# Layer 0 attention: the copy of the transposed probabilities moves from VectorE to ScalarE

### What is the reference?

```python
scores = jnp.einsum('bhnqd,bhnkd->bhnqk', qb, kb) * scale
scores = jnp.where(allowed, scores, NEG)
attn = jax.nn.softmax(scores, axis=-1)
out = jnp.einsum('bhnqk,bhnkd->bhnqd', attn, vb)          # local
...
lattn = jax.nn.softmax(lscores, axis=-1)                  # latent
lat_out = jnp.einsum('bhsl,bhld->bhsd', lattn, rv)
remote = lat_out @ rout_w + rout_b
gate = jax.nn.sigmoid(local @ gl_w + remote_h @ gr_w)
mixed = gate * local + (1.0 - gate) * remote_h
return mixed @ out_w + out_b
```

### Which lines change?

VectorE's copy of the transposed probabilities becomes a ScalarE copy. ScalarE computes the exponential of unit 0 first, and then, for each unit u, copies oT of unit u-1, copies the probabilities of u, and computes the exponential of u+1. On VectorE, the maximum of unit u+2 comes ahead of mixing stage 0, and in stages 1 to 4 right behind the instruction that empties psT. A new semaphore, loc_done, tells TensorE that stage 0 has read po; TensorE waits for it before it writes the first upright result of the next tile.

```diff
         scattered = sig("scattered", 16 * NBLK * TOPK)
         dchain = sig("dchain", DCHAIN)
         headchain = sig("headchain", 2, 2)
+        loc_done = sig("loc_done", NBLK)
         alone_p, alone_v, alone_t = sem("alone_p"), sem("alone_v"), sem("alone_t")
...
                             wait(pv_ok, u + 1)
                             ot_ok.raised_by(a.activation(oT[:, u % 2, :], po[:, 0, 0:P], ACT.Copy))
-                        for u in range(NU):
+                        def weights(u):
+
                             k0, nk = span(u)
                             at = 2 * P - nk if nk > LAT else 0
                             wait(max_ok, u + 1)
...
                                 ins = a.activation(pr[:, u % 2, h, at:at + nk], scored(u)[:, h, :], ACT.Exp,
                                                    bias=nmax[:, u % 2, h:h + 1], scale=1.0)
                             exp_ok.raised_by(ins)
-                            if u >= 2 and local(u - 2):
-                                sideways(u - 2)
+
+                        def copy_probs(u):
+
+                            k0, nk = span(u)
+                            wait(tr_ok, u + 1)
+                            if u >= 2:
+                                wait(pv_ok, u - 1)
+                            turned = psT[:, :].rearrange("p (h k q) -> p h k q", h=G, k=2)
+                            if nk == LAT:
+                                ins = a.activation(prT[0:LAT, u % 2, :, 0, :], turned[0:LAT, :, 0, :], ACT.Copy)
+                            elif nk == P:
+                                ins = a.activation(prT[:, u % 2, :, 1, :], turned[:, :, 1, :], ACT.Copy)
+                            else:
+                                ins = a.activation(prT[:, u % 2, :, :, :].rearrange("p h k q -> p (h k q)"), psT[:, :], ACT.Copy)
+                            cp_ok.raised_by(ins)
+
+                        weights(0)
+                        for u in range(NU):
+                            if u >= 1 and local(u - 1):
+                                sideways(u - 1)
+                            copy_probs(u)
                             if u > HG and u % (HG + 1) == 3:
                                 q = u // (HG + 1)
                                 wait(gate_in, q)
                                 gate_ok.raised_by(a.activation(eg[:, :], zg[:, :], ACT.Exp, scale=-1.0))
-                        sideways(NU - 2)
+                            if u + 1 < NU:
+                                weights(u + 1)
                         wait(gate_in, NBLK)
                         gate_ok.raised_by(a.activation(eg[:, :], zg[:, :], ACT.Exp, scale=-1.0))
...
                             tell(v.tensor_reduce(nmax[:, u % 2, :], scored(u), axis=AX.X, op=ALU.max,
                                                  negate=True), max_ok)
-                        def copy_probs(u):
-                            k0, nk = span(u)
-                            wait(tr_ok, u + 1)
-                            if u >= 2:
-                                wait(pv_ok, u - 1)
-                            if nk == LAT:
-                                ins = v.tensor_copy(prT[0:LAT, u % 2, :, 0, :],
-                                                    psT[0:LAT, :].rearrange("p (h k q) -> p h k q", h=G, k=2)[:, :, 0, :])
-                            elif nk == P:
-                                ins = v.tensor_copy(prT[:, u % 2, :, 1, :],
-                                                    psT[:, :].rearrange("p (h k q) -> p h k q", h=G, k=2)[:, :, 1, :])
-                            else:
-                                ins = v.tensor_copy(prT[:, u % 2, :, :, :].rearrange("p h k q -> p (h k q)"), psT[:, :])
-                            tell(ins, cp_ok)
-
                         def post_latent(q):
                             wait(pv_ok, (HG + 1) * (q + 1))
...
                             tell(v.tensor_tensor(lat[:, :, :], l[:, :, 0:HD],
                                                  linv[:, :].unsqueeze(2).to_broadcast([P, LH, HD]), ALU.mult), lat_done)
-                        def post(q, stage):
+                        def post(q, stage, then=None):
                             if stage == 0:
+                                if then is not None:
+                                    maxima(then)
                                 o = po[:, 1, :].rearrange("p (h d) -> p h d", d=VC)
                                 link(v.reciprocal(rinv[:, :], o[:, :, HD]))
                                 if q == 0:
                                     link(v.tensor_scalar(rinv[:, :], rinv[:, :], row_ok[:, 0:1], None, ALU.mult))
-                                link(v.tensor_tensor(loc[:, :, :], o[:, :, 0:HD],
-                                                     rinv[:, :].unsqueeze(2).to_broadcast([P, H, HD]), ALU.mult))
+                                tell(v.tensor_tensor(loc[:, :, :], o[:, :, 0:HD],
+                                                     rinv[:, :].unsqueeze(2).to_broadcast([P, H, HD]), ALU.mult), loc_done)
                             if stage == 1:
                                 wait(post_t, 4 * q + 1)
                                 tell(v.tensor_copy(latT[:, :], psT[0:LAT, 0:P]), post_cp)
+                                if then is not None:
+                                    maxima(then)
                             if stage == 2:
                                 wait(post_t, 4 * q + 2)
                                 tell(v.tensor_tensor(rem[:, :, :].rearrange("p h d -> p (h d)"), psT[:, 0:D], bro[:, :], ALU.add), post_cp)
+                                if then is not None:
+                                    maxima(then)
                                 link(v.tensor_tensor(t1[:, :, :], loc[:, :, :],
                                                      gl[:, :].unsqueeze(1).to_broadcast([P, H, HD]), ALU.mult))
                                 link(v.tensor_tensor(t2[:, :, :], rem[:, :, :],
...
                                 tell(v.tensor_tensor(mix[:, :, :], t1[:, :, :], rem[:, :, :], ALU.add), mix_ok)
                                 wait(post_t, 4 * q + 3)
                                 tell(v.tensor_copy(mixT[:, :, :].rearrange("p t n -> p (t n)"), psT[:, 0:D]), post_cp)
+                                if then is not None:
+                                    maxima(then)
                             if stage == 4:
                                 wait(post_t, 4 * q + 4)
                                 tell(v.tensor_tensor(s0[:, q, :], psT[:, 0:D], bo[:, :], ALU.add), post_cp)
+                                if then is not None:
+                                    maxima(then)
                         maxima(0)
                         maxima(1)
                         for u in range(NU):
-                            copy_probs(u)
                             if u > HG and u % (HG + 1) == 0:
                                 post_latent(u // (HG + 1) - 1)
-                            if u + 2 < NU:
+                            if u > HG:
+                                post(u // (HG + 1) - 1, u % (HG + 1), u + 2 if u + 2 < NU else None)
+                            elif u + 2 < NU:
                                 maxima(u + 2)
-                            if u > HG:
-                                post(u // (HG + 1) - 1, u % (HG + 1))
                         post_latent(NBLK - 1)
                         for stage in range(HG + 1):
                             post(NBLK - 1, stage)
...
                             g_ = u % (HG + 1)
                             wait(ot_ok, turned_up_to(u))
+                            if g_ == 0 and u > HG:
+                                wait(loc_done, u // (HG + 1))
                             o = po[:, 1, :].rearrange("p (t x g n) -> p t x g n", t=2, x=2, g=2)[:, g_ // 2, :, g_ % 2, :]
                             t.matmul(o, oT[:, u % 2, :], ident[:, :], start=True, stop=True, is_transpose=True)
```

More of the change, by code:

```diff
@@ L37 @@
 FAR = 1048576.0
-DCHAIN = 80
+DCHAIN = 76
 TURNS = 4
@@ L603, in _ @@
                         head_latent(b)
-                for s in (xnT_ok, proj_a, exp_ok, ot_ok, gate_ok, gelu_ok, ht_ok, silu_ok, xn2T_ok, esc_ok):
+                for s in (xnT_ok, proj_a, exp_ok, cp_ok, ot_ok, gate_ok, gelu_ok, ht_ok, silu_ok, xn2T_ok, esc_ok):
                     s.whole()
@@ L829, in _ @@
                         tell(v.tensor_copy(slot[:, :, :], slotf[:, :, :]), slot_ok)
-                for s in (var_ok, xn_ok, pooled_ok, proj_v, max_ok, cp_ok, lat_done, gate_in, mix_ok, post_cp,
+                for s in (var_ok, xn_ok, pooled_ok, proj_v, max_ok, loc_done, lat_done, gate_in, mix_ok, post_cp,
                           hvar_ok, ff_ok, x1_ok, var2_ok, xn2_ok, sel_ok, slot_ok, dchain, headchain):
```

### Where does the old version spend its time?

The page is one execution under the profiler, slowest core; times in us unless marked ns, Lnnn a source line. Parts: engine busy times, 40 slices in busy tenths (PEclk is TensorE's granted clock), DMA queues, the critical chain, the costliest instruction groups (busy, mean ns, idle before and its releaser), DMA issues. The chain is left out here.

```text
span 6702.2 us, 90047 instructions
## 1 busy us (share of the span) xinstructions
PE 5412.2 (81%) x28532; PEld 3528.7 (53%) x28696; DVE 5216.7 (78%) x6699; ACT 3384.5 (50%) x5886; POOL 3971.5 (59%) x2171
## 2 busy tenths in 40 slices
PE   5888888888888885887888878788788888878876
PEld 3555555555555552554554555455455555545553
DVE  5566566565665662999999999999999999999984
ACT  2333333333333332666666665665666666666651
POOL 1111111111111111999999999999999999999970
PEclk9999999999999997888888888888888888988887
DMA  2000000000000003324232232322423323232237
GB/s 105 28 23 19 18 22 29 18 17 17 17 17 17 17 17 106 119 81 130 84 124 94 86 124 87 125 90 83 132 84 118 98 89 121 85 125 90 87 121 255
DMA packets 276760, 522.35 MB, mean 78 GB/s; under 512 B 69386, under 2 KB 165008, under 8 KB 274994
## 3 DMA queue, kind: packets, MB, share of 16 engines
q1 hardware_dynamic: 241650, 493.06, 22.2%
q0 software_dynamic: 22560, 10.09, 0.8%
q10 hardware_dynamic: 12064, 13.17, 0.6%
HBM read 444.73 MB, written 107.19 MB: 82 GB/s over the span
## 5 line engine op out<-in xcount | busy, mean ns | idle before, releaser
L1792 POOL TENSOR_TENSOR m_dBu<-m_u,m_BC 128x1024 f32<-128x1024 f32 x1024 | 2483.2, 2537 | 6.9 <-issue 3.5
L1694 ACT ACTIVATE m_psH<-m_dt,m_al 128x512 f32<-128x512 f32 x2048 | 1326.5, 681 | 924.5 <-DVE m_hC L1891 595.7
L1556 PE MATMUL m_psY<-m_ident,m_hC 128*128 128x128 f32 x8192 | 1226.8, 308 | 504.9 <-DVE m_hC L1891 442.1
L1885 DVE TENSOR_TENSOR_SCAN m_psH<-m_psH,m_dBu 128x512 f32<-128x512 f32 x1280 | 1491.6, 1211 | 80.3 <-ACT m_psH L1694 49.1
L1556 PEld LDWEIGHTS m_psY<-m_ident,m_hC 128*128 128x128 f32 x8192 | 1088.2, 160 | 763.3 <-DVE m_hC L1891 557.4
L1782 POOL TENSOR_TENSOR m_hC<-m_hh,m_BC 128x1024 f32<-128x1024 f32 x384 | 967.0, 2518 | 178.4 <-DVE m_hh L1885 177.5
L1465 PE MATMUL m_psP<-m_xT,m_wi 128*128 128x512 f32 x2112 | 999.3, 619 | 65.7 <-DMA m_wi<-m_BC 60.9
L481 POOL TENSOR_SCALAR sb_rstd<-sb_mv 128x4 f32<-128x4 f32 x33 | 7.6, 231 | 1598.0 <-DVE sb_mv L620 1598.0
L1885 DVE TENSOR_TENSOR_SCAN m_hh<-m_psH,m_dBu 128x512 f32<-128x512 f32 x768 | 894.2, 1205 | 27.0 <-DVE m_yo L1857 11.9
L1891 DVE TENSOR_TENSOR m_hC<-m_psH,m_BC 128x1024 f32<-128x1024 f32 x640 | 783.8, 1225 | 81.9 <-DVE m_psH L1885 2.9
L561 ACT ACTIVATE sb_pr<-psS,sb_nmax 128x256 f32<-128x256 f32 (+2 forms) x1280 | 432.8, 421 | 619.0 <-DVE sb_nmax L677 618.6
(11 more groups left out here) (276 smaller groups left out, 7778.4 us busy)
## 6 DMA issues: line engine op xcount, KB each, us to landing
m_BC<-mixer_inputs SPq DMA_DIRECT2D x264, 1024.0 KB, 7.4
m_wi<-conv_weights SPq DMA_DIRECT2D x128, 512.0 KB, 3.2
expert_rows<-sb_empty SPq DMA_DIRECT2D x8, 1156.0 KB, 14.6
sb_xa<-x SPq DMA_DIRECT2D x17, 512.0 KB, 6.5
m_xT<-xn_feature_major SPq DMA_DIRECT2D x17, 512.0 KB, 4.9
m_wz<-f_win SPq DMA_DIRECT2D x17, 512.0 KB, 4.2
mixed_rows<-m_yo SPq DMA_DIRECT2D x17, 512.0 KB, 9.9
sb_xr<-x SPq DMA_DIRECT2D x16, 512.0 KB, 5.8
```

Of the source, the lines that this page charges most:

```text
L1556: ins = t.matmul(psY[:, i * P:(i + 1) * P], hC[:, v % NC, k, i * P:(i + 1) * P], ident[:, :], start=False, stop=(j == SUM_ORDER[-1] and k ...
L1694: ins = a.activation(psH[:, w % 2, k, :], dt[:, m, :], ACT.Exp, scale=al[:, d, m, 2 * j + k:2 * j + k + 1])
L1792: dBu_ok.raised_by(g.tensor_tensor(dBu[:, w % NB, :, :], u[:, m % 2, :].unsqueeze(1).to_broadcast([P, 2, S]), BC[:, j, 0, :, :], ALU.mult))
L1885: ins = v.tensor_tensor_scan(h[:, k, :], psH[:, w % 2, k, :], dBu[:, w % NB, k, :], 0.0, ALU.mult, ALU.add)
```

### How long did it take before?

| what | value |
|---|---|
| time, median of 3 runs | 6710.06 us (6692.63 to 6719.32) |
| profiled execution, its time and span | 6704.06 us, 6702.2 us |
| busy over the span: PE, DVE, ACT, POOL | 81%, 78%, 50%, 59% |
| in the window 1034 to 1084 us (two mixing periods): PE, DVE, ACT busy | 40.66, 33.80, 15.81 us |
| granted TensorE clock in that window, and in 1019 to 1034 us (first tile) | 0.93, 1.00 |
| transposes of the first tile's first four units start at | 1021.24, 1023.21, 1025.66, 1027.68 us |

### What happened to the run time?

Change in run time: -1.6%.

The kernel takes 6594.79 us (median of 8 runs, 6576.45 to 6600.31) against 6697.20 us before (median of 8 runs, 6681.53 to 6719.32). The ratio is 0.9838, with a 95% interval of 0.982 to 0.9857: 1.6% faster.

What follows compares the result with a forecast made beforehand. TensorE was taken to set the pace of layer 0's attention, stalling on VectorE. From 6710 us, 154 came off for 48 mixing periods, and 16 for the first tile and 15 for handovers were added: 6587 us, between 6540 and 6655.

Steps and rivals of the forecast that it cites:

- the mixing unit: Layer 0 attention, the unit of a period in which the previous tile is mixed: forecast at about 5.5 us.
- the latent unit: Layer 0 attention, the fifth unit of a tile, after four head groups: forecast at 4.6 us.
- the sum: Whole kernel: 6710 - 154 + 16 + 15, about 6587 us.
- the first tile: Layer 0 attention, first tile of each batch: units at about 2.6 us instead of 2.15, costing 16 us in all.
- handovers between the engines: Allowance of 15 us against the gain, for passing work between engines not counted elsewhere.
- The gain of the mixing periods: Layer 0 attention, second tile on: 3.2 us less in each of 48 periods, 154 us.
- The period: Layer 0 attention, one tile's first probability copy to the next: about 21.8 us instead of 25.04.
- TensorE's ring with ScalarE: Serial per unit: transposes 1.06, copy 1.02, exponential 1.57, some 0.2 for handovers, so 3.85 us.
- Half of the gain: Mixing periods of layer 0: half of the 3.2 us per period comes from a TensorE clock that stays up.
- the other half: Mixing periods of layer 0: half of the 3.2 us per period comes from TensorE's stalls on VectorE being removed.
- The rival: Transposes, copy and exponential take over 1 us more per unit; 26 us per period, about 6770 us; slower had chance 0.05.

### Why was the prediction right in its time and wrong in its terms?

The kernel became 1.6% faster because TensorE no longer waits behind VectorE in the mixing periods of layer 0, the stretches of a batch in which one tile's attention runs while the results of the tile before are mixed. A period is five units: four groups of heads, during one of which the gate mixes the results of the tile before (the mixing unit), and the latent unit. The waits that are gone are 7.8 us per batch at a like clock, 125 us in the 16 batches, and another 30 us came as TensorE's clock no longer falls in the middle of a batch. About 50 us were given back. Of these, 45 are in the tail of each batch, from its last copy of probabilities to its last mixing add: the clock is low there in 14 of 16 batches, where it was in 4.

- Forecast was 6587 us; measured are 6594.8. The forecast gain was 123 us from a base of 6710; measured are 102 from a base that eight runs put at 6697. That the time came so near is in part luck: the sum had 31 us against the gain, for the first tile and for handovers between the engines, of which 2.4 were seen, and nothing for the tail, which took 45.
- The gain of the mixing periods was forecast as 48 x 3.2 = 154 us, and is 155. The period was to be 21.8 us (its five units as forecast add up to 21.65) and is 20.7. TensorE's ring with ScalarE (transposes, copy, exponential) takes 3.67 us per unit instead of 3.85, the mixing unit 4.99, not 5.5, and the latent unit 4.68, not 4.6. But the third period of a batch holds four units, as its fifth falls into the tail, and its gain is 1.65 us only. The two errors of size cancel, which is luck too.
- Half of the gain, 1.6 us per period, was put down to a clock that stays up. This is the step that failed. The price of one fall was right: a middle period in which the clock fell took about 1.6 us more before (25.12 us against 23.54). But it fell in 18 of the 32 middle periods only. So the clock makes 1.9 of the 9.7 us per batch, a fifth, and the waits alone gave 3.4 and 2.9 us per middle period, where the other half, 1.6, was forecast.
- And the clock did not stay up: on average 8.9 us of a batch were at the low clock before the change and 13.1 after it. It moved from the middle periods, where TensorE now has few waits, to the last tile and the tail. In the last tile TensorE has waits of 1.52, 0.71 and 0.68 us and no scores of a later unit to put into them, and the same instructions of the tail take 18.2 us instead of 15.4. With 22 matmuls on constant data, whose results are not used, put into these waits, the low clock went to 1.4 us per batch, the tail to 14.6 us and the kernel to 6517.4 us, 77 us less. So the low clock, which the sum lacked, costs more than the 45 us seen against the kernel before, whose tail has some of it too.
- Why the clock falls in the tail so much more often than before is not shown. The kernel before has waits of 1.76, 0.70 and 0.83 us in its last tile, more in sum, but within 6.2 us where the three after the change lie within 4.4. With the copies on ScalarE, but the mixing steps still behind VectorE's maximum, the waits are 1.46, 0.71 and 0.68 us and 15 of 16 tails have low clock. With the mixing steps ahead of the maximum, but the copies still on VectorE, they are 2.31, 0.70 and 0.83 us and 5 of 16 have it. So the falls came with the copies on ScalarE, and not with the longer waits.
- The first tile was to cost 16 us and costs 0.15 us per batch, 2.4 us: the ring takes 2.38 us per unit there, where 2.6 was forecast, and the step into the second tile became 0.45 us shorter. The 15 us allowed for handovers were not seen anywhere.
- The rival was that the ring takes over a microsecond more per unit than the sum of its parts. It did not happen: TensorE waits 0.16 to 0.51 us for the exponential in it.

Which part did it: with the copies on ScalarE alone the kernel took 6699.2 us against 6695.0 before. The waits became 2.5 us per batch shorter, but mixing steps still stood behind a 1.22 us maximum, the clock fell in as many middle periods as before, and the tail grew by 2.5 us at its lower clock. With only the mixing steps put ahead of the maximum, so that the transpose buffer is emptied earlier, it took 6634.0 us, and the waits became 3.6 us per batch shorter. Together the two give 7.8 us: a mixing step has to come ahead of the maximum and must not stand behind a copy, and either one left in place keeps a part of the waits.

The Trainium skill, in "TensorE: Matmul & The Clock Gate", section "What's actually happening", says that the clock gate has two levels, 1.2 and 2.4 GHz, and that activity is what releases the lower one. The trace agrees, with granted clocks of 0.5 and 1.0 only and with the clock at 1.00 once the waits of the last tile are filled. In its section "HAM oscillation — how this bites in real kernels" the same page of the Trainium skill counts half of the throttled time as lost. By that, an estimate from the Trainium skill, 10.2 us of low clock in a tail would cost 5.1 us. Measured are 19.1 to 19.3 us against 14.6, so some 4.6. TensorE is busy 15.86 of the 18.37 us of one tail with low clock, so not all of that time hangs on it; that this makes the difference was not tested.

### What carries over to other kernels?

When an engine's waits are removed in the steady part of a loop, look at the ends of the loop too: there, the pipeline has no later work to put into its waits, and TensorE's clock can fall there instead. Where a small step that frees a shared buffer stands in one queue with a long one that has slack, put the small step first, and move what else stands ahead of it to an engine with room; here the move alone gave nothing, the order alone 0.9%, and both 1.6%. Work that keeps the clock up paid here only where it filled waits: the same 22 matmuls took 77 us off the kernel after the change, while in the kernel before they made the last tile 1.0 us longer per batch and the tail 0.7 us shorter. That kernel took 34 us more in all, most of it at a lower clock elsewhere, and the cause of that stays open.

### What did the runs show of the hardware?

The clock fell though the longest single wait of TensorE in the last tile was 1.52 us and TensorE was busy 13.19 of the 16.43 us of that stretch. How long it stays low differs a lot between batches that run the same instructions: 0 to 10.2 us of low clock in the tail after the change, with tails of 14.6 to 19.3 us.

The copy of 128 x 1024 fp32 values from PSUM to SBUF took 1.02 us on ScalarE and 1.22 us on VectorE. The Trainium skill's "VectorE: DVE Perf Modes", in the section on the TRN2 errata, has cycle counts for instructions from PSUM to SBUF, from which the estimates, with no speed-up by a perf mode, are (172 + 1024) / 1.2 GHz = 1.00 us on ScalarE and (120 + 1024) / 0.96 GHz = 1.19 us on VectorE. Both measurements agree within 3%.
